# Early-fusion block: two six-column layer norm chains and two powers a turn instead of one twelve-column chain, with the engines' lists, the PSUM banks and the waits ordered anew

## The chip, the cores and the metric

One core of a Trainium2 chip runs the whole program. The metric is the device time of one execution in microseconds (us). Lower is better.

## The reference, cut to what matters

```
h = concat([token, patches @ W + b] + pos, txt)            # 128 sequences of L = 325 rows, D = 128
x = layernorm(h)                                           # first norm
key, query = tanh(x @ Wk + bk) * pi, tanh(x @ Wq + bq) * pi
total = gate * causal(phase products) + (1 - gate) * causal(position products)
h = h + x + (total / norm) @ Wo + bo
x = layernorm(h)                                           # second norm
scores = sigmoid(x @ gate_w.T); the best 2 of 64 experts of a row, 256 rows an expert at most
h = h + silu(x @ sw1) * (x @ sw3) @ sw2 + weighted results of the 2 experts
```

The causal sums are computed as masked products of 325 x 325 scores with the value rows.

## The kernel before, in words

The 128 sequences go through in 64 pairs. There are two stages.

**First stage.** Every engine runs its own list once a turn; a turn starts one pair, and a list works on pairs of several ages (`p1` is the pair of one turn ago, `p4` of four). The loop is written out for all 64 turns, with some turns more for filling and emptying. Semaphores alone order the engines among each other; where both the producer and the consumer are on VectorE a semaphore is waited on too. The names that the text needs are:

- TensorE: `token` (patch product, L859), `token_rows` (L875), `transpose_1` and `transpose_2` (L992, L955: the normalised rows of the first and the second norm become columns), `values` (L1016), `angles` (L1023), `gates` (L867), `scores` (L897), `position_out` (L919), `phase_out` (L936), `project` (L1007), `logits` (L972), `logit_rows` (L999), `shared_1a`, `shared_1b`, `shared_3a`, `shared_3b` (L966, L978, L982, L962), `counts` (L906 to L912), `shared_out` (L883).
- ScalarE: `turn_columns_0`, `_1`, `_2` (L620: the patches of the next pair are reordered), `image_rows` (L681), `normal_1` (L703), `normal_2` (L690), `columns_1` and `columns_2` (L722, L697: they empty the banks of the two transposes), `angles` (L733), `distance` (L739), `waves` (L745, L746), `weighted_halves` (L753, L754), `gate` (L761), `logit_columns` (L710), `logit_rows` (L727), `shared_silu` (L715), `score_parts` (L767, L768).
- VectorE: bn_stats of the rows, the moments, masks, residuals, the two best experts of a row, and the slots in which its two rows are stored.
- GpSimd: `scatter`, twelve indirect DMAs a pair that write its rows into their experts' slots (L570), and the power -0.5 of the norms' variances (`rstd`, L556).
- SyncE: it issues all other DMAs: images, the spreading of the reordered patches, text rows, stores.

The norms of a turn are done in one chain of VectorE: `moments` (three instructions), `square`, `total`, `scaled`, each on 128x12. Columns 0 to 5 are the first norm of `p1`, columns 6 to 11 the second norm of `p3` (`BEHIND = 2` shifts its number). GpSimd then takes the power of all twelve, and `bias_scale` makes the biases.

PSUM has eight banks. A TensorE function waits until the function that used its bank last has been emptied.

**Second stage.** When all slots are written, 32 pairs of experts are worked through.

Of the kernel before, what the change touches and what calls it, by code (L numbers as in the profile page):

```python
# [18 lines left out]
D = 128  # L19
# [7 lines left out]
TILE = 128  # L27
# [77 lines left out]
BEHIND = 2  # L105


class Pair:
# [16 lines left out]
    def runs(self, more=0):  # L125
        return 0 <= self.c < PAIRS + more
# [80 lines left out]
def program(nc, t, out, slots_d):  # L207
    ctx = ExitStack()
    with ctx:
# [47 lines left out]
        neg_half = sb("neg_half", [128, 4 * NT])  # L257
# [9 lines left out]
        st = sb("st", [128, 2, 4 * NT, 6])  # L267
        ms = sb("ms", [128, 2, 4 * NT])
        dm = sb("dm", [128, 4 * NT])
        m2 = sb("m2s", [128, 4 * NT])  # L270
        dd = sb("dd", [128, 4 * NT])
        vs = sb("vs", [128, 4 * NT])
        ve = sb("ve", [128, 2, 4 * NT])
        rs = sb("rs", [128, 2, 4 * NT])
        nb = sb("nb", [128, 2, 4 * NT])
# [11 lines left out]
        h2 = sb("h2", [128, 2, 2 * NT, D])  # L287
        xs = sb("xs", [128, 4, 2 * NT, ROW])
# [38 lines left out]
        def part(*shape):  # L327
# [45 lines left out]
        names = """pe_tok pe_th pe_tx pe_k pe_v pe_g pe_sc pe_pf pe_pa0 pe_pa1 pe_ta0 pe_ta1 pe_tx2 pe_f1a  pe_lgt  pe_f3b pe_lg pe_wo pe_o  # L373
            v_ht  v_st1 v_mm v_dd v_vs v_ve v_nb v_v v_ma v_mb v_w v_u v_tot v_hb  v_h2 v_st2
             v_max v_lohi v_imax v_idx v_hot v_both v_bp v_cnt v_pick v_place v_over v_slot v_fin
              v_sg  v_sinv 
            a_d0 a_d1 a_d2 a_h a_xh a_xt a_th a_abs a_sin a_qs a_g a_x2 a_x2t a_lgt a_sl a_lg a_small
            p_rs""".split()
# [23 lines left out]
        def _(sp):  # L402
# [24 lines left out]
            def text(q):  # L427

                wait(sp, S["v_hb"], q, 2)
                txt = t["txt"][2 * q.c:2 * q.c + 2]  # L430
                sp.dma_start(h[:, q.u, :, 2, :], txt.rearrange("s p d -> p s d")).then_inc(s_txt[q.u], 16)
# [13 lines left out]
            def spread_1(q):  # L445

                sp.wait_ge(S["a_d1"], q.count())
                spread(q, 1)
# [14 lines left out]
            def body(k):  # L463
                n3 = k.back(-3)
                n2 = k.back(-2)
                n1 = k.back(-1)
                p3 = k.back(3)
                if n1.runs():
                    if not first(n1):
                        text(n1)  # L470
                empty_slots((k.c + 1) * 4 + 0)
                if n3.runs():
                    if not first(n3):
                        load(n3)
                empty_slots((k.c + 1) * 4 + 1)
                if p3.runs():
                    store(p3)
                empty_slots((k.c + 1) * 4 + 2)
                if n2.runs():
                    if not first(n2):  # L480
                        spread_2(n2)
                    if not first(n2):
                        spread_1(n2)
                    if not first(n2):
                        spread_0(n2)
                empty_slots((k.c + 1) * 4 + 3)
# [53 lines left out]
        def _(pool):  # L540
# [12 lines left out]
            def rstd(q):  # L553

                pool.wait_ge(S["v_ve"], q.count())
                g.tensor_tensor(out=rs[:, q.u], in0=ve[:, q.u], in1=neg_half[:, :], op=ALU.pow).then_inc(S["p_rs"], 1)  # L556
# [19 lines left out]
            def body(k):  # L576
                p4 = k.back(4)
                p8 = k.back(8)
                if p8.runs():
                    ready(p8)  # L580
                    scatter(p8, 0)
                    scatter(p8, 1)
                    scatter(p8, 2)
                if p4.runs(BEHIND):
                    rstd(p4)
                if p8.runs():
                    scatter(p8, 3)
                    scatter(p8, 4)
                    scatter(p8, 5)
            steps(body, 4, 8)  # L590
# [23 lines left out]
        def _(act):  # L614
# [13 lines left out]
            def turn_columns_1(q):  # L628

                wait_dma(act, s_spread[1], q, 2, 1)  # L630
                turn_columns(q, 1)

            def turn_columns_2(q):

                wait_dma(act, s_xin, q, 2 * C)
# [3 lines left out]
            def early(q, n):  # L639

                return (q.c, n) in ((0, 2), (0, 1), (0, 0))
# [36 lines left out]
            def image_rows(k):  # L678

                act.wait_ge(S["pe_th"], k.count())  # L680
                a.activation(h[:, k.u, :, 0:2, :], bank[:, 3, :].rearrange("p (s t d) -> p s t d", s=2, t=2),  # L681
                             ACT.Copy).then_inc(S["a_h"], 1)

            def normal_2(z):

                act.wait_ge(S["v_nb"], z.back(-BEHIND).count())
                wait_dma(act, s_scat, z, 4 * NT, 4)
                m = z.back(-BEHIND)
                for i in range(2 * NT):
                    ins = a.activation(xs[:, z.x, i, 0:D], h2[:, z.u, i, :], ACT.Identity,  # L690
                                       bias=nb[:, m.u, 2 * NT + i:2 * NT + i + 1], scale=rs[:, m.u, 2 * NT + i:2 * NT + i + 1])
                ins.then_inc(S["a_x2"], 1)

            def columns_2(z):

                act.wait_ge(S["pe_tx2"], z.count())
                a.activation(x2_t[:, :, :], bank[:, 1:3, 0:L], ACT.Copy).then_inc(S["a_x2t"], 1)  # L697

            def normal_1(k):

                act.wait_ge(S["v_nb"], k.count())
                for i in range(2 * NT):
                    ins = a.activation(xh[:, i, :], h[:, k.u, i // NT, i % NT, :], ACT.Identity,  # L703
                                       bias=nb[:, k.u, i:i + 1], scale=rs[:, k.u, i:i + 1])
# [7 lines left out]
            def shared_silu(z):  # L712

                act.wait_ge(S["pe_f1a"], z.count())
                a.activation(sl[:, :, :], bank[:, 0:2, 0:L], ACT.Silu).then_inc(S["a_sl"], 1)  # L715

            def columns_1(k):
# [4 lines left out]
                a.activation(x_t[:, :, :], bank[:, 1:3, 0:L], ACT.Copy).then_inc(S["a_xt"], 1)  # L722

            def logit_rows(z):

                act.wait_ge(S["pe_lg"], z.count())
                a.activation(lg[:, :, :].rearrange("p (s t) e -> p t s e", s=2),  # L727
                             bank[:, 6, 0:2 * NT * E].rearrange("p (t s e) -> p t s e", s=2, e=E), ACT.Copy).then_inc(S["a_lg"], 1)
# [19 lines left out]
            def weighted_halves(k):  # L748
# [6 lines left out]
                ins.then_inc(S["a_qs"], 1)  # L755

            def gate(k):

                act.wait_ge(S["pe_g"], k.count())
                wait(act, S["v_u"], k, 1)  # L760
# [9 lines left out]
            def body(k):  # L770
# [5 lines left out]
                if n1.runs():  # L776
                    if not early(n1, 2):
                        turn_columns_2(n1)
                if p4.runs():
                    score_parts(p4)  # L780
                if p2.runs():
                    weighted_halves(p2)
                if p4.runs():
                    shared_silu(p4)
                if n1.runs():
                    if not early(n1, 1):
                        turn_columns_1(n1)
                if p1.runs():
                    normal_1(p1)
                if p3.runs():  # L790
                    normal_2(p3)
                if p1.runs():
                    columns_1(p1)
                if k.runs():
                    image_rows(k)
                if p3.runs():
                    columns_2(p3)
# [3 lines left out]
                if p1.runs():  # L801
                    angles(p1)
                if p3.runs():
                    logit_columns(p3)
                if p1.runs():
                    distance(p1)
                if p3.runs():
                    logit_rows(p3)
                if p1.runs():
                    waves(p1)  # L810
                    gate(p1)
# [14 lines left out]
        def _(pe):  # L826
# [5 lines left out]
            for m in range(SHIFT):  # L832
                ins = tr(bank[0:KROWS, (4, 6)[m // 4], (m % 4) * D:(m % 4 + 1) * D], w_pad[:, m, :], ident)
            ins.then_inc(s_pre_pe, 1)
            pe.wait_ge(s_wload, 16 * N_W)
            tr(bank[:, 0, 0:TILE], pos_raw[:, 0, :], ident)
            tr(bank[:, 0, TILE:NIMG], pos_raw[0:T1, 1, :], ident[0:T1, 0:T1])
            tr(bank[:, 1, 0:E], gate_raw[:, :], ident[0:E, 0:E]).then_inc(s_pre_pe, 1)

            def position_products():  # L840
# [3 lines left out]
                mm(bank[:, 7, 0:L - TILE], feat[:, TILE:2 * TILE], feat[:, TILE:L], start=True, stop=False,  # L844
                   skip_group_check=True)
                mm(bank[:, 7, BELOW[1]:BELOW[1] + BELOW[2]], feat[:, NIMG:L], feat[:, 2 * TILE:L], start=False, stop=True,
                   skip_group_check=True).then_inc(s_pre_pe, 1)

            def token(k):
# [4 lines left out]
                wait(pe, S["a_g"], k, 2)  # L854
                if first(k):
                    pe.wait_ge(s_wtok, 1)
                for m in range(SHIFT):
                    r = slice(0, KROWS if m + (COPIES - 1) * SHIFT < P else KROWS - CP)
                    ins = mm(bank[:, 5, 0:2 * PATCHES], w_tok[r, m, :], xk[r, k.u, :, m, :],  # L859
# [3 lines left out]
            def gates(y):  # L863

                pe.wait_ge(S["v_v"], y.count())
                for s in range(2):
                    ins = mm(bank[:, 4 + s, 0:L], wg[:, :], x_t[:, s, :], start=True, stop=True)  # L867
                ins.then_inc(S["pe_g"], 1)

            def token_rows(k):  # L870

                pe.wait_ge(S["v_ht"], k.count())
                for s in range(2):
                    for i in range(2):
                        ins = tr(bank[:, 3, (2 * s + i) * D:(2 * s + i + 1) * D], h_t[:, s, i * TILE:(i + 1) * TILE], ident)  # L875
                ins.then_inc(S["pe_th"], 1)

            def shared_out(w):

                wait(pe, S["v_ht"], w, -4)  # L880
                for s in range(2):
                    for i, (t0, _) in enumerate(TILES):
                        ins = mm(bank[:, 4 + s, i * D:(i + 1) * D], su[:, s, t0:t0 + TILE], sw2[:, :], start=True, stop=True)  # L883
                ins.then_inc(S["pe_o"], 1)

            def scores(y):

                pe.wait_ge(S["a_qs"], y.count())
                pe.wait_ge(S["v_w"], y.count())
                wait(pe, S["a_sl"], y, 2)  # L890
                for i, (t0, _) in enumerate(TILES):
                    for s in range(2):
                        r = slice(64 * s, 64 * s + 64)
                        b = (6, 1)[s]
# [6 lines left out]
            def counts(w):  # L901

                pe.wait_ge(S["v_bp"], w.count())
                flat = both[:, :, :].rearrange("p t e -> p (t e)")
                n = 2 * NT + 1
                mm(bank[:, 0, 0:n * E], below[:, :], flat, start=True, stop=False)  # L906
                halves = bank[:, 0, 0:2 * NT * E].rearrange("p (j i e) -> p j i e", i=2, e=E)
                mm(halves[:, :, 1, :], ones[:, :], both[:, 0:2 * NT, :].rearrange("p (j i) e -> p j i e", i=2)[:, :, 0, :],
                   start=False, stop=False)
                for j in range(NT):  # L910
                    c = 2 * j + 2
                    ins = mm(bank[:, 0, c * E:n * E], ones[:, :], two[:, j:j + 1, :].to_broadcast([128, n - c, E]),  # L912
# [716 lines left out]
```

## Time and profile before

| | us |
|---|---|
| median of 3 runs (lowest, highest) | 1673.38 (1672.61, 1673.84) |
| the profiled execution: its time | 1672.14 |
| its span | 1670.3 |
| TensorE busy (share of the span) | 1475.3 (88%) |
| VectorE busy | 1425.8 (85%) |
| ScalarE busy | 1246.2 (75%) |
| GpSimd busy | 1231.8 (74%) |

The shares are means over both stages. A busy share of an engine says how much of the time it had work, not that its work was what the others waited for. GpSimd's time to issue an indirect DMA shows only in part: some 0.3 us ahead of each is not counted as busy.

### The profile page before, as it was taken

To read this page: it belongs to the slowest core of one execution; us is meant where nothing else is said; L and a number is where in the kernel's file an instruction comes from. 1 tells how busy PE (TensorE), PEld (TensorE's weight loads), DVE (VectorE), ACT (ScalarE), POOL (GpSimd) and SP (SyncE) were. 2 spreads that over 40 slices of the span, in tenths; PEclk is the share of its full clock that TensorE was granted. 3 is DMA by queue.
4 is the path that set the end of the run, shared out by engine and by line. 5 is a ranking of instruction groups with operands and counts; after the bars stand their busy time and mean duration, and the time that the engine had idled before them with its cause. 6 is when DMAs were issued, how large, how long until landed. Compare 5 with 4: busy or idle time off the path is not lost.

```text
span 1670.3 us, 30735 instructions
## 1 busy us (share of the span) xinstructions
PE 1475.3 (88%) x9222; PEld 1134.6 (68%) x9222; DVE 1425.8 (85%) x5700; ACT 1246.2 (75%) x2190; POOL 1231.8 (74%) x973
## 2 busy tenths in 40 slices
PE   2689999999999999999999999999999972776762
PEld 1467777777777777777777777777777751555551
DVE  3369999999999999999999999999999983786661
ACT  2699999999999999999999999999999740111110
POOL 0117878777878787778787878787777786688887
PEclk8899999999999999999999999999999995998885
DMA  9967776777676767666666676676675102576653
GB/s 154 243 155 146 149 148 142 139 134 129 125 124 122 121 115 117 114 113 114 117 118 118 118 118 118 117 115 115 112 115 103 43 17 62 96 117 93 103 81 34
DMA packets 259612, 193.58 MB, mean 116 GB/s; under 512 B 65049, under 2 KB 238932, under 8 KB 259448
## 3 DMA queue, kind: packets, MB, share of 16 engines
q1 hardware_dynamic: 206040, 172.87, 54.8%
q0 software_dynamic: 51200, 17.87, 9.3%
q10 hardware_dynamic: 2208, 0.89, 0.4%
q8 instruction: 74, 1.21, 0.4%
q14 instruction: 90, 0.74, 0.2%
HBM read 84.28 MB, written 83.73 MB: 101 GB/s over the span
## 4 chain that ended last, share of the span: by engine, by line
PE 63%; POOL 14%; issue 8%; DMA 5%; DVE 4%; ACT 3%; SPq 2%; POOLq 0%; DVEq 0%
PE bank L859 11%; POOL out_rows L603 10%; PE bank L936 7%; PE bank L919 6%; PE bank L1007 5%; PE bank L883 5%; POOL slot_rows L570 4%; PE bank L1016 4%; PE bank L897 4%; PE bank L867 3%; DMA img<-img 3%; PE bank L1023 2%; PE bank L992 2%; PE bank L955 2%; PE bank L982 2%
## 5 line engine op out<-in xcount | busy, mean ns | idle before, releaser
L570 POOL DMA_INDIRECT slot_rows<-xs,slot x768 | 877.9, 1143 | 276.6 <-issue 253.3
L620 ACT ACTIVATE img<-img 84x980 f32<-84x980 f32 x190 | 340.0, 1790 | 22.0 <-DMA img<-in_x 12.8
L859 PE MATMUL bank<-img,w_tok 126*128 126x392 f32 (+1 forms) x640 | 228.5, 505 | 32.9 <-DMA img<-img 27.3
L603 POOL DMA_INDIRECT out_rows<-img,etok x128 | 198.7, 1552 | 54.7 <-issue 35.7
L556 POOL TENSOR_TENSOR rs<-ve,neg_half 128x12 f32<-128x12 f32 x66 | 152.2, 2307 | 92.9 <-DVE ve L1236 88.2
L859 PEld LDWEIGHTS bank<-img,w_tok 126*128 126x128 f32 (+1 forms) x640 | 123.7, 195 | 120.3 <-DMA img<-img 25.7
L919 PEld LDWEIGHTS bank<-pos_a,v 128*128 128x128 f32 x768 | 139.8, 190 | 42.6
L690 ACT ACTIVATE xs<-h,nb,rs 128x128 f32<-128x128 f32 x384 | 154.1, 481 | 4.9 <-DVE nb L1241 4.9
L919 PE MATMUL bank<-pos_a,v 128*128 128x325 f32 (+2 forms) x768 | 155.6, 338 | 0.0
L703 ACT ACTIVATE xh<-h,nb,rs 128x128 f32<-128x128 f32 x384 | 154.0, 480 | 0.7 <-DVE nb L1241 0.7
L936 PE MATMUL bank<-a_t,v 128*128 128x325 f32 (+2 forms) x768 | 148.9, 343 | 0.3 <-DVE a_t L1295 0.3
L820 ACT ACTIVATE img<-bank 128x256 f32<-128x256 f32 x32 | 12.3, 384 | 175.7 <-PE bank L1085 175.7
L936 PEld LDWEIGHTS bank<-a_t,v 128*128 128x128 f32 x768 | 125.4, 190 | 21.8 <-DVE a_t L1295 0.5
L1113 PE MATMUL bank<-img,mate 128*128 128x128 f32 x504 | 77.1, 316 | 64.8 <-issue 64.8
L1113 PEld LDWEIGHTS bank<-img,mate 128*128 128x128 f32 x504 | 71.0, 225 | 71.6 <-issue 71.5
L1007 PEld LDWEIGHTS bank<-wo,tot 128*128 128x128 f32 x768 | 90.5, 191 | 32.6 <-issue 30.5
L697 ACT ACTIVATE x_t<-bank 128x650 f32<-128x650 f32 x64 | 45.7, 713 | 80.3 <-PE bank L955 80.3
L883 PE MATMUL bank<-sw,su 128*128 128x128 f32 x768 | 104.0, 286 | 0.0
L1007 PE MATMUL bank<-wo,tot 128*128 128x128 f32 x768 | 102.7, 284 | 0.5 <-DVE tot L1360 0.5
L897 PEld LDWEIGHTS bank<-kq 64*128 64x128 f32 x768 | 65.7, 186 | 50.1 <-issue 33.5
L1016 PE MATMUL bank<-wv,x_t 128*128 128x128 f32 x768 | 96.2, 275 | 0.8 <-ACT x_t L722 0.8
L883 PEld LDWEIGHTS bank<-sw,su 128*128 128x128 f32 x768 | 93.3, 196 | 0.0
(196 smaller groups left out, 3576.3 us busy)
## 6 DMA issues: line engine op xcount, KB each, us to landing
img<-in_x SPq DMA_DIRECT2D x384, 150.1 KB
img<-img SPq DMA_DIRECT2D x254, 160.8 KB
img<-img SPq DMA_DIRECT2D x128, 128.6 KB
out_rows<-fin SPq DMA_DIRECT2D x128, 128.0 KB
slot_rows<-xs,slot POOLq DMA_INDIRECT x768
slot_rows<-init_rows SPq DMA_DIRECT2D x16, 540.0 KB, 10.2
img<-slot_rows SPq DMA_DIRECT2D x32, 270.0 KB
h<-in_txt SPq DMA_DIRECT2D x64, 128.0 KB, 4.8
```

Of the source, the lines that this page charges most:

```text
L556: g.tensor_tensor(out=rs[:, q.u], in0=ve[:, q.u], in1=neg_half[:, :], op=ALU.pow).then_inc(S["p_rs"], 1)
L570: g.indirect_dma_start(out=slots_d, out_offset=bass.IndirectOffsetOnAxis(ap=slot[0:nt, q.x, r, part:part + 1], axis=0), in_=xs[0:nt, q.x, ...
L603: g.indirect_dma_start(out=out, out_offset=bass.IndirectOffsetOnAxis(ap=etok[:, q.load, m:m + 1], axis=0), in_=ysum[:, q.load, m, :], in_o ...
L620: a.activation(cols[:, b0:b0 + nb, :], raw[:, q.u, :].rearrange("p (t b) -> p b t", b=P)[:, b0:b0 + nb, :], ACT.Copy)\
L690: ins = a.activation(xs[:, z.x, i, 0:D], h2[:, z.u, i, :], ACT.Identity, bias=nb[:, m.u, 2 * NT + i:2 * NT + i + 1], scale=rs[:, m.u, 2 * ...
L703: ins = a.activation(xh[:, i, :], h[:, k.u, i // NT, i % NT, :], ACT.Identity, bias=nb[:, k.u, i:i + 1], scale=rs[:, k.u, i:i + 1])
L859: ins = mm(bank[:, 5, 0:2 * PATCHES], w_tok[r, m, :], xk[r, k.u, :, m, :], start=(m == 0), stop=(m == SHIFT - 1))
L883: ins = mm(bank[:, 4 + s, i * D:(i + 1) * D], su[:, s, t0:t0 + TILE], sw2[:, :], start=True, stop=True)
L919: ins = mm(bank[:, 6 + s, i * TILE:L], v[:, y.u, s, i, :], pos_a[:, BEGIN[i]:BEGIN[i + 1]], start=(i == 0), stop=(i == NT - 1))
L936: ins = mm(bank[:, 6 + s, i * TILE:L], v[:, y.u, s, i, :], flat[:, BEGIN[i]:BEGIN[i + 1]], start=(i == 0), stop=(i == NT - 1))
L1007: ins = mm(bank[:, s, i * D:(i + 1) * D], tot[:, s, t0:t0 + TILE], wo[:, :], start=True, stop=True)
L1016: ins = mm(bank[:, 4 + s, i * D:(i + 1) * D], x_t[:, s, t0:t0 + TILE], wv[:, :], start=True, stop=True)
```

## The change

The chain of twelve columns becomes two of six, each with its own tiles, semaphores and power; `BEHIND` goes. The first norm of pair k is now worked in turn k and the second norm of `p2` in the same turn. All four lists are in a new order, several functions are moved by a turn, nearly all PSUM banks are assigned anew, and so are the waits that guard them. SyncE's list is changed too. What is computed stays.

The parts of the diff that the prediction speaks of:

```diff
-            def moments(q):
-                wait(dve, S["v_st1"], q, 0)
-                wait(dve, S["v_st2"], q, 2)
-                TT(ms[:, q.u], st[:, q.u, :, 1], st[:, q.u, :, 4], ALU.add)
-                TT(dm[:, :], st[:, q.u, :, 1], st[:, q.u, :, 4], ALU.subtract)
-                TT(m2[:, :], st[:, q.u, :, 2], st[:, q.u, :, 5], ALU.add).then_inc(S["v_mm"], 1)
+            def moments_1(q):
+                dve.wait_ge(S["v_st1"], q.count())
+                TT(ms1[:, q.u], st1[:, q.u, :, 1], st1[:, q.u, :, 4], ALU.add)
+                TT(dm1[:, :], st1[:, q.u, :, 1], st1[:, q.u, :, 4], ALU.subtract)
+                TT(m21[:, :], st1[:, q.u, :, 2], st1[:, q.u, :, 5], ALU.add).then_inc(S["v_mm1"], 1)
...
+            def moments_2(q):
...
GpSimd
-                p4 = k.back(4)
-                p8 = k.back(8)
-                if p8.runs():
-                    ready(p8)
-                    scatter(p8, 0)
-                    scatter(p8, 1)
-                    scatter(p8, 2)
-                if p4.runs(BEHIND):
-                    rstd(p4)
-                if p8.runs():
-                    scatter(p8, 3)
-                    scatter(p8, 4)
-                    scatter(p8, 5)
+                if p6.runs():
+                    scatter(p6, 5)
+                if p5.runs():
+                    ready(p5)
+                    scatter(p5, 0)
+                    scatter(p5, 1)
+                    scatter(p5, 2)
+                    scatter(p5, 3)
+                if k.runs():
+                    rstd_1(k)
+                if p2.runs():
+                    rstd_2(p2)
+                if p5.runs():
+                    scatter(p5, 4)
...
TensorE
             def shared_1b(z):
-                wait(pe, S["v_h2"], z, -1)
-                mm(bank[:, 1, 0:L], sw1[:, :], x2_t[:, 1, :], start=True, stop=True)
+                pe.wait_ge(S["a_lg"], z.count())
+                mm(bank[:, 7, 0:L], sw1[:, :], x2_t[:, 1, :], start=True, stop=True).then_inc(S["pe_f1b"], 1)
...
             def logit_rows(z):
                 pe.wait_ge(S["a_lgt"], z.count())
+                wait(pe, S["v_v"], z, -2)
                 for i, (t0, _) in enumerate(TILES):
-                    ins = tr(bank[:, 6, i * TILE:(i + 1) * TILE], lg_t[:, t0:t0 + TILE], ident)
+                    ins = tr(bank[:, 7, i * TILE:(i + 1) * TILE], lg_t[:, t0:t0 + TILE], ident)
```

The lists of a turn after the change, with the age of the pair:

```
TensorE  phase_out_0(p2) transpose_1(p1) phase_out_1(p2) transpose_2(p3) values(p1) angles(p1) logits(p3)
         project(p2) token(k) gates(p1) logit_rows(p3) token_rows(k) shared_1a(p3) shared_1b(p3)
         shared_3a(p3) shared_3b(p3) scores(p1) counts(p4) position_out_1(p1) position_out_0(p1) shared_out(p3)
ScalarE  columns_2(p3) turn_columns_1(n1) turn_columns_2(n1) angles(p1) score_parts(p4) distance(p1)
         logit_columns(p3) waves(p1) weighted_halves(p1) logit_rows(p3) image_rows(k) gate(p1)
         shared_silu(p3) turn_columns_0(n1) normal_1(k) normal_2(p2) columns_1(k)
VectorE  shared_product(p4) scaled_2(p3) mask_1(p2) bias_scale_1(p1) mask_0(p2) score_inverse(p5)
         running(p5) bias_scale_2(p3) top_values(p4) weigh_position(p2) gate_weights(p5) pick(p5)
         low_high(p4) places(p5) over_full(p5) add_shared(p4) slots(p5) weigh_sets(p2) mix(p2)
         top_indices(p4) residual_bias(p2) score_reciprocal(p4) residual(p1) indices(p4) second_rows(p2)
         value_rows(p1) second_stats(p2) score_low(p4) token_sum(k) one_hot(p4) text_stats(k)
         moments_2(p2) score(p4) either(p4) image_stats(k) moments_1(k) score_sum(p4) square_1(k)
         total_1(k) square_2(p2) scaled_1(k) total_2(p2) block_pairs(p4)
SyncE    load(n3) spread_2(n2) store(p3) spread_1(n2) spread_0(n2) text(n2)
```

## Rows read from the trace of the kernel before

**Rows 1.** Windows view: length, then busy us (instructions) of PE, PEld, DVE, ACT, POOL; clock.

```profile
600.00:900.00 300.00, 300.00 (x1873) 232.07 (x1872) 288.83 (x1086) 277.22 (x488) 238.33 (x192) 1.00 0.69 116
```

**Rows 2.** Chain of waits, one turn: start us, us, what.

```profile
702.76 3.30 PE bank L859 x10
...
709.35 0.44 PE bank L875 x4
...
712.52 0.57 PE bank L955 x6
713.09 1.34 PE bank L1016 x12
...
718.63 1.06 PE bank L919 x6
...
722.49 0.55 PE bank L966 x2
723.04 3.29 PE bank L859 x10
```

**Rows 3.** Timeline of TensorE: start us, us, what.

```profile
813.74 0.73 PE L955 MATMUL bank<-const,xs 128*128 128x128 f32 x6
```

**Rows 4.** Timeline of ScalarE, one turn, in brackets idle time before and its releaser.

```profile
814.51 0.71 ACT L697 ACTIVATE x_t<-bank 128x650 f32<-128x650 f32 x1 [1.17 <-PE bank L955]
815.12 1.92 ACT L620 ACTIVATE img<-img 84x980 f32<-84x980 f32 x1
816.93 0.53 ACT L733 ACTIVATE ph_t<-bank,bkq 128x325 f32<-128x325 f32 x1
...
817.67 1.03 ACT L739 ACTIVATE ph_a<-ph_t,const 128x325 f32<-128x325 f32 x2
818.96 0.49 ACT L727 ACTIVATE lg<-bank 128x384 f32<-128x384 f32 x1 [0.26 <-PE bank L999]
819.35 0.83 ACT L745 ACTIVATE kq<-ph_a,half_pi 128x650 f32<-128x650 f32 x1
820.08 0.56 ACT L746 ACTIVATE kq<-ph_a,half_pi 128x325 f32<-128x325 f32 x1
...
821.22 1.54 ACT L620 ACTIVATE img<-img 84x784 f32<-84x784 f32 x1
...
822.99 0.56 ACT L753 ACTIVATE kq<-kq,wcol 32x325 f32<-32x325 f32 x1
...
825.30 0.71 ACT L715 ACTIVATE sl<-bank 128x650 f32<-128x650 f32 x1
```

**Rows 5.** Timeline of VectorE, the twelve-column chain and a later product.

```profile
801.83 0.16 DVE L1395 TENSOR_SCALAR hi<-top 128x12 f32<-128x12 f32 x1
801.90 0.16 DVE L1226 TENSOR_TENSOR dd<-dm 128x12 f32<-128x12 f32 x1
802.10 0.17 DVE L1231 SCALAR_TENSOR_TENSOR vs<-dd,m2s 128x12 f32<-128x12 f32 x1
...
804.50 1.02 DVE L1262 TENSOR_TENSOR hot<-const,xs 128x384 bf16<-128x384 f32 x2
```

**Rows 6.** Groups of GpSimd, 600 to 900 us: busy us, mean ns | idle before.

```profile
L570 POOL DMA_INDIRECT slot_rows<-xs,slot x177 | 204.0, 1152 | 60.4 <-issue 58.9 <-DVE slot L1338 1.5
```

**Rows 7.** Timeline of GpSimd: a small copy of the set-up, a power.

```profile
13.63 0.21 POOL L550 COPY init_rows<-const 128x8 f32<-128x8 f32 x1
...
802.60 2.30 POOL L556 TENSOR_TENSOR rs<-ve,neg_half 128x12 f32<-128x12 f32 x1
```

**Rows 8.** Timelines of TensorE and GpSimd where the first stage fills and empties.

```profile
50.56 5.53 PE L859 MATMUL bank<-img,w_tok 126*128 126x392 f32 x10 [20.59 <-DMA img<-img]
...
1312.74 3.46 PE L859 MATMUL bank<-img,w_tok 126*128 126x392 f32 x10
...
1323.44 0.97 POOL L570 DMA_INDIRECT slot_rows<-xs,slot  x1 [0.66 <-issue]
...
1412.47 0.98 POOL L570 DMA_INDIRECT slot_rows<-xs,slot  x1 [0.30 <-issue]
```

More of the change, by code:

```diff
@@ L123, in x, with runs @@
         return self.c % 4
[L125 to L126 removed]
+    def runs(self):
+        return 0 <= self.c < PAIRS
     def count(self):
@@ L474, in body @@
                         load(n3)
+                empty_slots((k.c + 1) * 4 + 0)
+                if n2.runs():
+                    if not first(n2):
+                        spread_2(n2)
                 empty_slots((k.c + 1) * 4 + 1)
@@ L775, in body @@
                 p4 = k.back(4)
[L776 to L784, printed above, removed]
+                if p3.runs():
+                    columns_2(p3)
                 if n1.runs():
@@ L787, in body @@
                         turn_columns_1(n1)
+                    if not early(n1, 2):
+                        turn_columns_2(n1)
                 if p1.runs():
-                    normal_1(p1)
+                    angles(p1)
+                if p4.runs():
+                    score_parts(p4)
+                if p1.runs():
+                    distance(p1)
                 if p3.runs():
-                    normal_2(p3)
+                    logit_columns(p3)
                 if p1.runs():
-                    columns_1(p1)
+                    waves(p1)
+                    weighted_halves(p1)
+                if p3.runs():
+                    logit_rows(p3)
                 if k.runs():
                     image_rows(k)
+                if p1.runs():
+                    gate(p1)
                 if p3.runs():
-                    columns_2(p3)
+                    shared_silu(p3)
                 if n1.runs():
@@ L800, in body @@
                         turn_columns_0(n1)
[L801 to L811, printed above, removed]
+                if k.runs():
+                    normal_1(k)
+                if p2.runs():
+                    normal_2(p2)
+                if k.runs():
+                    columns_1(k)
             steps(body, -1, 4)
@@ L1068, in body @@
                     logits(p3)
+                if p2.runs():
+                    project(p2)
+                if k.runs():
+                    token(k)
+                    if first(k):
+                        position_products()
+                if p1.runs():
+                    gates(p1)
+                if p3.runs():
+                    logit_rows(p3)
+                if k.runs():
+                    token_rows(k)
+                if p3.runs():
+                    shared_1a(p3)
+                    shared_1b(p3)
+                    shared_3a(p3)
+                    shared_3b(p3)
+                if p1.runs():
+                    scores(p1)
+                if p4.runs():
+                    counts(p4)
+                if p1.runs():
+                    position_out_1(p1)
+                    position_out_0(p1)
+                if p3.runs():
+                    shared_out(p3)
             steps(body, 0, 4)
```

403 lines of the change are left out of this document (209 added, 194 removed).

## The prediction, made before the changed kernel had run

> **What bounds the kernel now.** I read four views. The windows view first: from 600 to 900 us TensorE is busy 300.00 of 300, VectorE 288.83, ScalarE 277.22, GpSimd 238.33, at full clock [rows 1]. So TensorE's work sets the turn, and the others are close behind. The chain of waits then gives the turn: `token` (L859) starts at 702.76 and again at 723.04, 20.28 us later, and each piece between is TensorE's, with no wait in it [rows 2]. Hence a new order can't make a full turn shorter; it can only lose, or save at the two ends. The reader should look next for what each list needs of 20.28 us without its waits:
>
> - VectorE: 288.83 / 300 x 20.28 = 19.53 busy [rows 1]; the rest are waits and latencies.
> - ScalarE: 18.74 busy [rows 1]; it waits 1.17 for the second transpose's columns and 0.26 for the logit rows [rows 4].
> - GpSimd: twelve DMAs of 1.152 [rows 6], eleven gaps of about 0.30 [rows 8], one power of 2.30 [rows 7] and some 0.3 around it: 13.82 + 3.3 + 2.3 + 0.3 = 19.7. It looks 79% busy but has only some 0.6 to spare.
>
> **The change part by part.**
>
> *Seven more small instructions on VectorE.* An independent small one starts 0.07 after the one before it (801.83, 801.90), one that waits for the one before it 0.20 (801.90, 802.10) [rows 5]. Seven chain instructions at 0.08 are 0.56; exposed latencies stay about the same, as others are laid between (`score_sum`, `square_2`, `total_2`). 19.53 + 0.56 = 20.1, below 20.28. Bounds: 0.5 (all hidden latency) and 7 x 0.20 = 1.4 (all exposed), which would give 20.9. I take 0.56, as the new list has one bare pair (`square_1`, `total_1`) where the old had two. The cover is 0.2 at a 20.28 turn; without it the excess adds to the turn directly.
>
> *Two powers of six for one of twelve.* No row has a power of 128x6. Bounds: half of 2.30, 1.15, if only columns count; 2.30, if they don't. The small copy of 128x8 took 0.21 in all [rows 7], so what an instruction costs by itself is at most about that, and (2.30 - 0.2) / 12 = 0.175 a column gives 0.2 + 6 x 0.175 = 1.25. I take 1.25: GpSimd then needs 19.7 - 2.3 + 2 x 1.25 + 0.1 = 20.0. By the upper bound it would need 22.1.
> The Trainium skill (GPSIMD Engine Reference, Architecture) says that each of eight cores owns 16 partitions at 16 lanes, and that one instruction costs a dispatch of tens of cycles. By that, 128 lanes take one column at a time and the power is all but proportional to the columns: 1.2 or so, and the same sum.
> Behind the powers wait the scatters. They have the slots of `p5` early enough if the turn is 20.0 or more.
>
> *ScalarE's list and the wait of `shared_1b`.* This is what I find on the path. In the new list ScalarE empties the columns of `transpose_2` (`columns_2`), and ten functions later `logit_rows`; TensorE's `shared_1b` now writes bank 7, which `logit_rows` has to empty first (`a_lg`). Between those two points TensorE has work of its own, and the question is which side is longer.
>
> TensorE: from the end of the issue of `transpose_2` to `shared_1b` it runs `values`, `angles`, `logits`, `project`, `gates` and `logit_rows`, which stood side by side before, from 713.09 to 718.63: 5.54; `token` 3.30; `token_rows` 0.44; `shared_1a` 0.55 [rows 2]. Together 9.83. The six transposes take 0.57 until `values` starts [rows 2], but their last result is there 0.73 after they began (813.74 to 814.47) [rows 3], and ScalarE starts 0.04 later [rows 4]. So it starts 0.20 into these 9.83.
>
> ScalarE, start to start [rows 4]: `columns_2` 0.61 (814.51 to 815.12); `turn_columns_1` with `angles` and `logit_columns` 2.55 (815.12 to 817.67); `turn_columns_2` with `score_parts` 1.77 (821.22 to 822.99); `distance` 1.03 less 0.10 of overlap = 0.93; `waves` 0.73 (819.35 to 820.08) + 0.56 + 0.04, since `weighted_halves` now follows directly and waits for its end; `weighted_halves` 2.31 (822.99 to 825.30); `logit_rows` 0.49. Together 0.61 + 2.55 + 1.77 + 0.93 + 1.33 + 2.31 + 0.49 = 9.99. With 0.20 ahead and 0.05 to release TensorE: 10.24.
>
> So TensorE stands still for 10.24 - 9.83 = 0.41 at `shared_1b` once a turn, and the turn becomes 20.69. It can't be made up: the rest of the ring, `shared_1b` to the next `transpose_2`, is TensorE's own dense work. Bounds: 0.2 if the overlaps of ScalarE are each a few hundredths larger, 0.6 if the restart of TensorE costs a weight load more (0.1) and a few waits cost 0.1.
>
> *What waits behind it.* After `logit_rows` come `image_rows` and `gate`: `scores` gets `a_g` some 0.5 ahead of its new time, and `image_stats` gets its rows later than VectorE could take them. VectorE thus stands about 0.6 a turn there, which is just 20.69 - 20.1. `counts` then has its pairs some 0.3 ahead. The power of the first norm starts about 1.9 after `image_stats`; its result at 1.25 is there 0.3 before `bias_scale_1` wants it, and that of the second 0.6 before. `normal_2` ends about 0.7 before `transpose_2`. None of these adds.
>
> *SyncE.* The loads of images stand ahead of the spreads, and `store` between two spreads. Reordered columns of chunk 0 are ready some 11 us before their `token`, where 7 do now. Cost 0; if late, the next `token` is.
>
> *The ends.* From `token` of pair 1, held by a DMA until 50.56, to that of pair 63 at 1312.74 [rows 8] it takes 1262.2 for 62 turns, 4.5 more than 62 x 20.28. After: 62 x 20.69 = 1282.8, less what the first turns, in which `shared_1b` doesn't run yet, save: between 8 and -4, I take 2. That is +18.6. Emptying: the first scatter of pair 59 starts 10.7 after the last `token`, and GpSimd then works through to 1413.4 [rows 8]. By the new lists `slots(p5)` is some 16.6 after `token`, 6.6 later; of its three powers of 2.3 two of 1.25 stay, 4.3 less. +2.3. The second stage is not touched.
>
> Sum against the profiled execution: 1672.1 + 18.6 + 2.3 = 1693.0. The median of the runs is 1.2 above that execution: **1694**.
>
> **The rivals.**
>
> *A, forecast: ScalarE's stretch holds `shared_1b` 0.3 to 0.6 a turn.* From 62 x 0.3 = 18.6 with the ends at -8 + 2.3, which gives 1686, to 62 x 0.6 = 37.2 with the ends at -4, which gives 1706.
>
> *B, it doesn't hold, and the time is not longer.* The place is the same: if ScalarE's ten functions take under 9.58 in the new order, TensorE stays dense, and the turn is 20.28 to 20.35 (the next tightest ring, rows to `image_stats` to `counts`, allows 20.35). Then +0 to 4.3, with the ends from -8 to +5: 1667 to 1680. For it: ScalarE's overlaps differ from pair to pair by 0.1, and I have not seen these pairs side by side. Against: 0.41 is four times that.
>
> *C, a second ring.* VectorE at 1.4 more, or scatters that run slower in their new places (1.152 is a mean; one alone takes 0.97 [rows 8]), give a turn of 21.0 to 21.3: 62 x 0.7 to 1.0, 1706 to 1735. For it: VectorE and GpSimd have under 0.7 to spare. Against: that slack is there in each turn, not only on average.
>
> *D, the power doesn't shrink with its columns.* GpSimd needs 22.1, 62 x 1.8 = 112: about 1785. It decides from (20.69 - 17.5) / 2 = 1.6 a power.
>
> *E, the shared port.* In this trace `one_hot` (L1262), with both inputs from SBUF, starts at 804.50 while the power runs from 802.60 to 804.90, and takes 1.02 for two [rows 5, 7]; I see no blocking. If every power did block VectorE for its 1.25, 2.5 a turn would come on top of 20.1: 22.6, 62 x 2.3 = 143, about 1815. The Trainium skill (SBUF — State Buffer, Who interferes with whom) states such an exclusive lock between a GpSimd instruction that reads SBUF and one of VectorE with two SBUF inputs; this row speaks against it holding for the whole power.
>
> **How the numbers follow.** A 0.60, B 0.20, C 0.12, D 0.05, E 0.03. A measurement of this kernel tells 0.2% (3.3 us) from no change, so B splits into faster 0.09 and same 0.11; 0.01 of A's lower tail goes to same: faster 0.09, same 0.12, slower 0.79. The range must leave out D and E and most of C, and reach over B: 1668 to 1714. The likeliest case's own is 1686 to 1706.
>
> **What the changed profile would show.** Right: the windows view has PE at about 98% in mid-stage with a turn near 20.7; TensorE waits 0.4 a turn ahead of `shared_1b` for ScalarE's `logit_rows`; VectorE waits at `image_stats` for ScalarE; ScalarE's wait ahead of `columns_2` is still there, near 1 us; the power takes about 1.25. Wrong: PE at 100% (B); VectorE or GpSimd without waits and a turn over 20.9 (C, D); VectorE products that stretch while a power runs (E). The prediction fails above all if ScalarE's stretch is 0.4 shorter than summed.

## The result: slower by 1.7%, and the profile after

The changed kernel takes 1700.08 us (median of 8 runs, 1697.2 to 1709.98), the kernel before 1672.96 us on the same chip: a ratio of 1.017, 95% interval 1.015 to 1.019. The prediction was 1694, range 1668 to 1714. The profiled execution took 1699.54 us (span 1697.7), 27.4 more than that of before; the sum had given 20.9 more.

The windows view of the same stretch as in [rows 1], with the same columns:

```profile
600.00:900.00 300.00, 298.07 (x1838) 225.89 (x1837) 288.04 (x1187) 274.64 (x481) 231.78 (x205) 1.00 0.75 114
```

TensorE is no longer busy all the time, at a full clock still, and VectorE and GpSimd are busy for less of it than before. So no engine is full. The chain of waits says what closes the turn, where [rows 2] had TensorE alone (start, us, what):

```profile
703.63 0.50 ACT lg L739
704.17 0.82 PE bank L984 x2
...
714.28 0.58 PE bank L961 x6
...
715.49 3.40 ACT img L632 x2
718.88 0.42 ACT ph_t L745
...
724.26 0.50 ACT lg L739
724.80 0.81 PE bank L984 x2
```

L739 is `logit_rows` of ScalarE, L984 TensorE's `shared_1b`, L961 `transpose_2`. The ring is TensorE from `shared_1b` to `transpose_2`, then ScalarE from `columns_2` to `logit_rows`, which releases `shared_1b` again 20.63 after the last time. The timeline of ScalarE answers to [rows 4] (start, us, what, in brackets idle time before and its releaser):

```profile
797.38 0.71 ACT L708 ACTIVATE x_t<-bank 128x650 f32<-128x650 f32 x1 [0.91 <-PE bank L961]
797.99 3.40 ACT L632 ACTIVATE img<-img 84x980 f32<-84x980 f32 x2
801.29 0.51 ACT L745 ACTIVATE ph_t<-bank,bkq 128x325 f32<-128x325 f32 x1
...
806.76 0.49 ACT L739 ACTIVATE lg<-bank 128x384 f32<-128x384 f32 x1
```

From `columns_2` (L708) to the end of `logit_rows` it is 797.38 to 807.25, 9.87, with no wait in it. The timeline of TensorE at the same place:

```profile
801.30 3.46 PE L866 MATMUL bank<-img,w_tok 126*128 126x392 f32 x10
...
806.45 0.71 PE L971 MATMUL bank<-x_t,sw 128*128 128x325 f32 x2
807.31 0.81 PE L984 MATMUL bank<-x_t,sw 128*128 128x325 f32 x2
807.96 0.71 PE L988 MATMUL bank<-x_t,sw 128*128 128x325 f32 x2
...
821.94 3.46 PE L866 MATMUL bank<-img,w_tok 126*128 126x392 f32 x10
```

`shared_1a` (L971) issues for 0.55, to 807.00; `shared_1b` starts 0.31 later. From `token` to `token` it is 20.64. The waits view, 600 to 900 us (engine, what it waited for, then us in total, times, longest), names the same pair under the weight loads, and shows who waits behind it:

```profile
POOL rs L559 <- DVE ve L1240: 13.8, 14, 1.3
ACT x_t L708 <- PE bank L961: 12.8, 14, 0.9
PEld bank L984 <- ACT lg L739: 9.7, 15, 0.7
...
DVE st L1311 <- ACT h L693: 7.4, 15, 0.5
```

The first of these four is GpSimd waiting for the variances ahead of its first power, nearly 1 us a turn: it has time to spare, and so has VectorE, which waits 0.5 a turn for the image rows. The timeline of GpSimd, two powers of six columns where [rows 7] has one of twelve:

```profile
809.70 1.37 POOL L559 TENSOR_TENSOR rs<-ve,neg_half 128x6 f32<-128x6 f32 x1 [1.29 <-DVE ve L1240]
811.06 1.31 POOL L564 TENSOR_TENSOR rs<-ve,neg_half 128x6 f32<-128x6 f32 x1
```

And where the pipeline fills, the timeline of TensorE in the first turns:

```profile
53.15 4.39 PE L866 MATMUL bank<-img,w_tok 126*128 126x392 f32 x10
...
62.78 2.44 PE L901 MATMUL bank<-kq 64*128 64x325 f32 x12 [3.71 <-ACT gt L770]
65.15 4.07 PE L924 MATMUL bank<-pos_a,v 128*128 128x325 f32 x12
...
84.20 1.32 PE L901 MATMUL bank<-kq 64*128 64x325 f32 x12 [3.70 <-ACT gt L770]
```

`scores` (L901) waits 3.7 in each of the first two turns for ScalarE's `gate` (L770). What holds `gate` is in the timeline of ScalarE:

```profile
52.19 1.28 ACT L745 ACT_TABLE_LOAD   x1
...
55.09 1.28 ACT L757 ACT_TABLE_LOAD   x1
...
60.63 1.28 ACT L770 ACT_TABLE_LOAD   x1
61.93 0.80 ACT L770 ACTIVATE gt<-bank,bg_half 128x650 f32<-128x650 f32 x1
```

Three loads of a function table (ScalarE's table of the functions it computes) lie between `columns_1` and the first `gate`. Eight of them lie between 52 and 109 us, and none later in the first stage.

The 27.4 us split like this, from the starts of `token` and of the last scatter:

| part | before | after | difference | in the sum |
|---|---|---|---|---|
| start to `token` of pair 1 | 50.56 | 53.15 | +2.6 | 0 |
| 62 turns, to `token` of pair 63 | 1262.2 | 1284.5 | +22.3 | +18.6 |
| from there to the last scatter | 99.7 | 101.0 | +1.3 | +2.3 |
| rest (second stage) | 259.6 | 260.9 | +1.3 | 0 |

Of the 62 turns the first three take 60.3 before and 67.5 after; the other 59 take 1201.9 and 1217.0, which is 20.63 each after.

### The profile page after: what moved, and what is told of

It is laid out like the page before. It is cut to its first block, busy times and chain, and to the rows that moved or that the text cites. A ratio compares the mean times of both kernels' runs of the same rounds, so it can differ in the third digit from the quotient of the medians.

```text
span 1697.7 us, 31172 instructions
## 1 busy us (share of the span) xinstructions
PE 1488.1 (88%) x9222; PEld 1124.6 (66%) x9222; DVE 1444.3 (85%) x6132; ACT 1254.0 (74%) x2190; POOL 1216.5 (72%) x1035
## 4 chain that ended last, share of the span: by engine, by line
PE 39%; ACT 33%; POOL 12%; issue 11%; DMA 3%; DVE 1%; ACTq 1%; SPq 0%; POOLq 0%; DVEq 0%
ACT img L632 12%; POOL out_rows L615 9%; PE bank L924 8%; PE bank L942 8%; PE bank L889 5%; PE bank L901 5%; ACT kq L766 4%; ACT ph_a L751 3%; POOL slot_rows L578 3%; PE bank L984 3%; ACT kq L757 3%; ACT kq L765 2%; PE bank L998 2%; PE bank L961 2%; PE bank L967 2%
## 5 line engine op out<-in xcount | busy, mean ns | idle before, releaser
L578 POOL DMA_INDIRECT slot_rows<-xs,slot x768 | 843.5, 1098 | 245.2 <-issue 239.0
L632 ACT ACTIVATE img<-img 84x980 f32<-84x980 f32 x190 | 334.6, 1794 | 13.5 <-DMA img<-in_x 13.5
L866 PE MATMUL bank<-img,w_tok 126*128 126x392 f32 (+1 forms) x640 | 225.0, 499 | 5.4 <-DMA img<-img 5.4
L559 POOL TENSOR_TENSOR rs<-ve,neg_half 128x6 f32<-128x6 f32 x64 | 87.4, 1365 | 163.6 <-DVE ve L1240 163.3
L866 PEld LDWEIGHTS bank<-img,w_tok 126*128 126x128 f32 (+1 forms) x640 | 118.3, 193 | 79.7 <-issue 9.6
L942 PE MATMUL bank<-a_t,v 128*128 128x325 f32 (+2 forms) x768 | 156.1, 339 | 0.0
L942 PEld LDWEIGHTS bank<-a_t,v 128*128 128x128 f32 x768 | 130.4, 190 | 21.3
L924 PEld LDWEIGHTS bank<-pos_a,v 128*128 128x128 f32 x768 | 127.8, 194 | 23.9 <-issue 1.6
L828 ACT ACTIVATE img<-bank 128x256 f32<-128x256 f32 x32 | 12.3, 383 | 177.1 <-PE bank L1092 177.1
L889 PE MATMUL bank<-sw,su 128*128 128x128 f32 x768 | 99.5, 279 | 0.5 <-DVE su L1405 0.4
L901 PEld LDWEIGHTS bank<-kq 64*128 64x128 f32 x768 | 66.2, 188 | 46.8 <-issue 27.7
L901 PE MATMUL bank<-kq 64*128 64x325 f32 (+2 forms) x768 | 85.8, 356 | 8.1 <-ACT gt L770 8.1
L1022 PEld LDWEIGHTS bank<-wv,x_t 128*128 128x128 f32 x768 | 92.1, 194 | 1.1 <-ACT x_t L733 1.1
```

The lines of the kernel that those rows point to most:

```text
L578: g.indirect_dma_start(out=slots_d, out_offset=bass.IndirectOffsetOnAxis(ap=slot[0:nt, q.x, r, part:part + 1], axis=0), in_=xs[0:nt, q.x, ...
L632: a.activation(cols[:, b0:b0 + nb, :], raw[:, q.u, :].rearrange("p (t b) -> p b t", b=P)[:, b0:b0 + nb, :], ACT.Copy)\
L866: ins = mm(bank[:, 0, 0:2 * PATCHES], w_tok[r, m, :], xk[r, k.u, :, m, :], start=(m == 0), stop=(m == SHIFT - 1))
L889: ins = mm(bank[:, s, i * D:(i + 1) * D], su[:, s, t0:t0 + TILE], sw2[:, :], start=True, stop=True)
L901: ins = mm(dst, kq[r, y.u, 0, t0:t0 + TILE], kq[r, y.u, 1, i * TILE:L], start=(i < 2), stop=(i != 1), skip_group_check=True)
L924: ins = mm(bank[:, 5 + s, i * TILE:L], v[:, y.u, s, i, :], pos_a[:, BEGIN[i]:BEGIN[i + 1]], start=(i == 0), stop=(i == NT - 1))
```

## The experiments

There are nine kernels, seven of them derived from the changed kernel and two from the kernel before. Each was timed beside the kernel before, whose median was between 1672.2 and 1673.7. Ratios are to that kernel.

### Is it the wait at `shared_1b`, and what comes after it?

**`turn_columns_2` moved out of the stretch**, from between `columns_2` and `angles` to behind `shared_silu` on ScalarE:

```
 if not early(n1, 1):
     turn_columns_1(n1)
-if not early(n1, 2):
-    turn_columns_2(n1)
...
 shared_silu(p3)
+if not early(n1, 2):
+    turn_columns_2(n1)
```

> Theory (ScalarE's stretch from columns_2 to logit_rows holds shared_1b): 1.45 us leave the stretch of 9.87, so TensorE never waits at shared_1b and the turn falls from 20.64 to 20.28 to 20.35; 60 turns x 0.29 to 0.36 = 17 to 22 us less than the changed kernel, about 1678 to 1683. Rival 1 (the fourteen small instructions or the two powers set the turn): the turn stays 20.64, 1697 to 1701. Rival 2 (a second ring, the rows for image_stats and the pairs for counts, lies close behind): a turn of 20.5, about 1692.

Measured: 1697.11 us (1694.69 to 1698.32), ratio 1.0146 (1.0125 to 1.0167). The expectation missed. The wait at `shared_1b` is gone, but from 600 to 900 us TensorE is busy only 293.73, and turns of 20.23 to 20.5 stand beside turns of 21.4 to 21.7. The time alone would also fit rival 1, that nothing changes; the trace doesn't, as the turn is no longer 20.63. The chain of waits around 700 us (SPq is SyncE's queue) runs through a different ring:

```profile
702.84 1.45 ACT img L632
704.31 0.79 SPq L442
...
705.94 0.55 SPq L465
...
709.07 0.75 SPq L442
...
709.85 6.98 DMA img<-img
...
716.88 3.56 PE bank L866 x10
```

The moved function (L632) ends at 704.29, and the issue of `spread_2` (L442) follows. SyncE's list has `spread_2` first, which waits for it, and then `store` (L465), `spread_1` and `spread_0`; each issue takes 0.4 to 0.8. The last of them is issued at 709.81, its transfer takes 7 us, and `token` (L866) waits for it. My "SyncE: cost 0" held for the order in which it was said; it doesn't hold for this one.

**The same with SyncE's list put in the order in which the columns are ready:**

```
+def spread_1(q):
+    sp.wait_ge(S["a_d1"], q.count())
...
-spread_2(n2); store(p3); spread_1(n2); spread_0(n2)
+spread_1(n2); store(p3); spread_2(n2); spread_0(n2)
```

> The run with turn_columns_2 late, and SyncE's list mended to it: spread_1 with its own wait first, spread_2 behind store. Theory (in that run spread_2 stood in SyncE's list waiting for the late columns, and store, spread_1 and spread_0 behind it, so token waited for its DMA): the wait of token is gone or small, turn 20.28 to 20.4, about 1678 to 1687. Rival (the transfers are late whatever the order): the turn stays near 20.6, 1694 to 1698.

Measured: 1676.45 us (1673.18 to 1679.63), ratio 1.0016 (1.0006 to 1.0026). That is below the 1678 to 1687 of the theory. No wait for a DMA is left in mid-stage, TensorE is busy 300.00 of 300, and the turn is 20.23, less than the 20.28 that the theory took for the floor. So the 1.3% between these two ratios, some 21 us, lay in the order of one queue.

**`turn_columns_1` ahead of `columns_2`**, which also takes it out of the stretch (half of its 1.8 us then lie in the 0.9 for which ScalarE waited for `transpose_2`, and `columns_2` starts later by the rest):

```
-columns_2(p3)
 if not early(n1, 1):
     turn_columns_1(n1)
+columns_2(p3)
```

> The changed kernel with turn_columns_1 ahead of columns_2 on ScalarE, in the 0.9 us that ScalarE waits there; SyncE's waits keep their order, since turn_columns_2 stays where it is. Theory: 1.81 us leave the stretch, columns_2 starts up to 0.8 later, so the ring is 1.0 shorter than 20.64 and TensorE's own 20.28 is the turn again: 60 x 0.36 = 21 us less, about 1677 to 1682. Rival (another ring at 20.5 to 20.6, as the two runs with a late turn_columns_2 and a late shared_1b had): 1690 to 1698.

Measured: 1677.45 us (1675.61 to 1678.9), ratio 1.0025 (1.0014 to 1.0037). One function moved by one place gives back some 23 of the 27 us, with all the rest of the change in place. Windows view, 600 to 900 us, and the chain of waits of one turn by line:

```profile
600.00:900.00 300.00, 300.00 (x1866) 230.63 (x1865) 293.74 (x1199) 278.08 (x487) 246.99 (x208) 1.00 0.78 116
```

```profile
by line: POOL slot_rows L578 57.7%; issue 39.8%; POOL rs L559 2.5%; POOL rs L564 2.2%; POOLq L578 0.9%
```

TensorE reads 300.00 of 300, and yet the chain names GpSimd alone, whose twelve scatters, two powers and gaps now fill the turn: its wait ahead of the first power, 13.8 us in 300 in the changed kernel, is all but gone. But TensorE has no wait either. Its timeline, where the changed kernel has 0.86 from `shared_1a` to `shared_1b` and 0.65 from there to `shared_3a`:

```profile
813.42 0.71 PE L972 MATMUL bank<-x_t,sw 128*128 128x325 f32 x2
813.97 0.71 PE L985 MATMUL bank<-x_t,sw 128*128 128x325 f32 x2
814.52 0.71 PE L989 MATMUL bank<-x_t,sw 128*128 128x325 f32 x2
```

Both steps are 0.55 here. From start to start the other functions take what they take in the changed kernel, to 0.01 or so, and 20.64 - 0.31 - 0.10 is 20.23, the turn. TensorE's own list in the new order thus explains the turn as well as GpSimd does. The scatters are not of a fixed length (groups view, 600 to 900 us, the changed kernel and this one):

```profile
L578 POOL DMA_INDIRECT slot_rows<-xs,slot x175 | 192.8, 1102 | 54.6 <-issue 54.6
L578 POOL DMA_INDIRECT slot_rows<-xs,slot x178 | 207.3, 1165 | 53.1 <-issue 53.1
```

At 1.102 a scatter GpSimd would have some 0.7 to spare in this turn. Which of the two engines holds it is not shown.

**`shared_1b` put last of the four shared products**, on TensorE (with one more wait on `v_fin`, as `shared_3a` now meets the bank earlier):

```
 shared_1a(p3)
-shared_1b(p3)
 shared_3a(p3)
 shared_3b(p3)
+shared_1b(p3)
```

> shared_1b goes behind shared_3b in TensorE's list. Theory: its wait for logit_rows is covered by 1.1 us of other matmuls, but shared_3b now comes 0.6 earlier and meets the end of image_rows (807.74 in the changed kernel's trace against 807.60 by TensorE's list), so a stall of 0.1 to 0.25 stays there: turn 20.4 to 20.5, about 1687 to 1693. Rival (VectorE or GpSimd sets the turn): no change, 1697 to 1701.

Measured: 1697.33 us (1696.23 to 1698.72), ratio 1.0148 (1.0129 to 1.0167); the turn is 20.56. It missed by more than 4 us, and the time alone would fit the rival; the chain of waits says otherwise:

```profile
702.05 0.50 ACT h L693
...
702.59 0.81 PE bank L967 x2
...
712.14 0.58 PE bank L961 x6
```

`shared_3b` (L967) now waits for `image_rows` (L693), the function that follows `logit_rows` on ScalarE. ScalarE's part of the ring is longer by its 0.50, TensorE's part from the waiting product on is shorter by the 0.55 of `shared_3a`, and the ring as a whole is shorter by 0.07. A ring through a whole list isn't opened by shifting the point where it is met by one place.

**The stretch made longer**: a copy of one more bank half into an unused tile in `logit_columns`.

```
+a.activation(pad[:, :], bank[:, 2, 0:L], ACT.Copy)
```

> One more copy of the same size as logit_columns (128x325, 0.32 start to start) stands in ScalarE's stretch, its output is not used. Theory: each turn grows by 0.32 to 0.35, so 60 turns make 19 to 21 us, about 1719 to 1721; TensorE's wait at shared_1b grows from 0.3 to 0.6. Rival (ScalarE isn't on the path; it waits 0.9 and 0.56 a turn and can absorb a copy): no change, 1697 to 1702.

Measured: 1719.71 us (1719.46 to 1721.53), ratio 1.0285 (1.0266 to 1.0304). The chain of waits has the copy as a piece of 0.33, and the wait under the weight loads has grown from 9.7 to 13.7 us in 300:

```profile
709.82 0.33 ACT pad L722
```

```profile
PEld bank L986 <- ACT lg L741: 13.7, 14, 1.0
```

59 turns take 1236.9 in place of 1217.0, 0.34 more each. What is added to this stretch is added to the turn, one for one.

### Is it the split itself?

**Before, with every instruction of the chain as two of six columns and the power as two**, lists and banks as they were:

```
-TT(dm[:, :], st[:, q.u, :, 1], st[:, q.u, :, 4], ALU.subtract)
+for c in (slice(0, 2 * NT), slice(2 * NT, 4 * NT)):
+    TT(dm[:, c], st[:, q.u, c, 1], st[:, q.u, c, 4], ALU.subtract)
...
-g.tensor_tensor(out=rs[:, q.u], ..., op=ALU.pow)
+for half in (slice(0, 2 * NT), slice(2 * NT, 4 * NT)):
+    g.tensor_tensor(out=rs[:, q.u, half], ..., op=ALU.pow)
```

> The kernel before with its old lists, but each instruction of the twelve-column chain done as two of six columns and the power as two of 128x6. Theory: VectorE needs 20.1 and GpSimd 19.7 - 2.3 + 2 x 1.34 + 0.1 = 20.2 of a 20.28 turn, so nothing or little is lost: 1672 to 1679. Rival (the split itself costs the 27 us, whatever the order): about 1700.

Measured: 1674.83 us (1672.51 to 1676.77), ratio 1.0015 (1.0005 to 1.0024). The windows view, 600 to 900 us, and the timeline of GpSimd:

```profile
600.00:900.00 300.00, 300.00 (x1870) 231.95 (x1869) 293.38 (x1196) 277.70 (x490) 236.23 (x207) 1.00 0.68 115
```

```profile
702.54 2.66 POOL L557 TENSOR_TENSOR rs<-ve,neg_half 128x6 f32<-128x6 f32 x2 [0.23 <-DVE ve L1245]
```

VectorE is busy (293.38 - 288.83) / 300 x 20.28 = 0.31 longer a turn, the two powers take 2.66 where one took 2.30, and the turn stays 20.28. The split costs engines that had room.

### What do the first turns cost?

**Before, with one function called early**: a Silu of one column in the set-up, right behind its two Sin calls.

```
+a.activation(warm_2[:, :], neg_half[:, 0:1], ACT.Silu)
```

> The kernel before with one Silu on a spare tile in the set-up. Its table also serves Tanh and Sin (no load is seen after the first Silu at 111 us), so the eight loads of 1.28 us from 61 us on become one early. Theory: ScalarE sets the pace while the stage fills, and 3.8 to 9 us are saved: 1663 to 1669. Rival (the first turns wait for their images): 1671 to 1674.

Measured: **1660.84 us** (1657.07 to 1664.81), ratio 0.9936 (0.992 to 0.9953). It is the fastest kernel here, and it gained more than expected. The timeline of ScalarE, set-up and then the same place as above (L735 and L747 are `angles` and `waves`):

```profile
27.62 1.28 ACT L678 ACT_TABLE_LOAD   x1
28.91 0.20 ACT L678 ACTIVATE warm<-neg_half 128x1 f32<-128x1 f32 x1
...
59.53 0.53 ACT L735 ACTIVATE ph_t<-bank,bkq 128x325 f32<-128x325 f32 x1
60.09 1.02 ACT L741 ACTIVATE ph_a<-ph_t,const 128x325 f32<-128x325 f32 x2
61.15 0.84 ACT L747 ACTIVATE kq<-ph_a,half_pi 128x650 f32<-128x650 f32 x1
```

All eight loads in the turns are gone, for one that is added at 27.62: the table that is loaded for this Silu also serves the tanh, the sine and the rest. The 62 turns from `token` of pair 1 take 1249.9 in place of 1262.2. That `token` starts at 48.59 (before: 50.56), but most of these 2 us are not the Silu's: already the first reordering of an image on ScalarE, which waits for a DMA, starts at 32.21 in place of 33.87. The profiled execution was also the fastest of four, 1657.07, so it shows more than the median gained.

**The changed kernel with `turn_columns_1` first and the early Silu:**

> Both edits on the changed kernel: turn_columns_1 first, and the early Silu. Theory: the turn of 20.28, and of the 7 us that the first turns lost against before, where the table loads of 1.28 lie in ScalarE's stretch, 5 to 9 come back: 1669 to 1677. Rival: the loads are hidden, as in the run without them, 1677 to 1682.

Measured: 1667.45 us (1665.35 to 1671.26), ratio 0.9975 (0.9964 to 0.9987); 10.0 less than without the Silu, a little more than the 5 to 9 expected, from a turn of 20.23.

**The changed kernel with the early Silu alone.** The edit is the one line above.

> The changed kernel with one Silu of one column in the set-up, its lists as they are. Theory: the time that the prediction missed lies in the first turns, where TensorE waits for a gate function that stands behind table loads of 1.28 us each. Without the loads the steady turn stays 20.63 to 20.65 with its wait at shared_1b, the three turns from the token of pair 1 take some 57 in place of 67.4, so that the first turns save about what the prediction gave them (62 turns in 1272 to 1278 in place of 1284.5), and the time is 10 to 12 lower than that of the changed kernel, 1686 to 1690. Rival: TensorE's waits in the first turns come from the new order of ScalarE's list and the loads lie beside them; then less than 3 is saved and the time stays at 1694 or above.

Measured: 1689.35 us (1688.27 to 1690.9), ratio 1.0095 (1.0081 to 1.011). The timeline of TensorE in the first turn:

```profile
60.55 1.32 PE L903 MATMUL bank<-kq 64*128 64x325 f32 x12 [1.75 <-ACT gt L772]
61.81 2.43 PE L926 MATMUL bank<-pos_a,v 128*128 128x325 f32 x12
```

The wait for `gate` is 1.75 in place of 3.71. The three first turns take 57.4 in place of 67.5, the other 59 take 1217.0 as they did, and TensorE is busy 298.21 of 300 in mid-stage. So the two costs are separate: one each turn at `shared_1b`, one in the first three turns through table loads.

## Why the prediction was right, and where its sum was not

**The place and the turn: right.** The changed kernel lost at the place named. ScalarE's stretch was summed as 9.99 and is 9.87: the two functions of reordering with the score parts take 3.50 in place of 1.81 + 1.77, and the other pieces are a hundredth or two shorter or the same. TensorE's own side is 807.31 - 797.18 - 0.31 = 9.82, summed as 9.83. The wait is 0.31 (0.41), the turn 20.63 (20.69). `shared_1b` itself takes 0.10 longer from start to start than without the wait (0.65, 0.55); the prediction had such a restart only in its upper bound. The longer stretch of one experiment and the shorter one of two others move the turn as the ring says, so this is shown, not only argued.

**The floor: too high by 0.05.** That a new order can't make a full turn shorter took TensorE's 20.28 as fixed. The three kernels with the new lists in which `shared_1b` doesn't wait (`turn_columns_1` first, the same with the Silu, the mended order of SyncE) run at 20.23 to 20.24; the functions of TensorE take a few hundredths more or less by what stands beside them.

**Rival B**, that it doesn't hold, fell for this kernel, and two experiments show its world: 1676 and 1677, inside its 1667 to 1680.

**VectorE: twice too high.** Seven small instructions were to add 0.56 of busy time; busy time a turn rose from 19.53 to 288.04 / 300 x 20.63 = 19.81, by 0.28. That they follow at 0.08 is true (the chain's first three start at 808.68, 808.77 and 808.85). Where the other half went is not shown; a small instruction counts as busy for 0.16, so one that starts in the tail of another adds little. It waits 0.5 at the image rows (0.6).

**The power: right in kind, low by 0.09.** 1.37 and 1.31, against 1.25 by a fixed part of 0.2. From 2.30 for twelve and 1.34 for six it is 0.16 a column and 0.38 fixed. Rival D is out: the power shrinks.
The Trainium skill (GPSIMD Engine Reference, Architecture) gives 128 lanes in all and a dispatch of tens of cycles, from which I estimated 1.2; the rows have a larger fixed part than that, and they decide.

**Rival E**: no product of VectorE stretched, neither in the changed kernel nor where only the split was made, and its busy time rose by 0.3 and not by 2.5. `bias_scale_1`, with both inputs in SBUF, starts at 811.33 in the changed kernel, inside the second power, and takes 0.15.

**GpSimd: need summed as 20.0.** With `turn_columns_1` first it is full at 20.24: 12 x 1.165 for the scatters, 2.69 for two powers and 3.58 of gaps (53.1 / 300 x 20.24); I had 13.82, 2.5 and 3.7. In the changed kernel it has 0.9 a turn to spare. Rival C, a second ring, didn't come at the 21.0 that it was given; whether GpSimd or TensorE holds the turn at 20.24 is open. Two more rings stood just behind the first: that of `image_rows`, 0.07 shorter, and SyncE's queue once `turn_columns_2` moves.

**The ends: the failed step.** It was "less what the first turns, in which `shared_1b` doesn't run yet, save: between 8 and -4, I take 2". With 62 x 20.63 = 1279.1 the turns took 1284.5, so the first turns didn't save 2 but lost 5.4, outside the bounds. The kernel before loses 1262.2 - 62 x 20.28 = 4.8 there (the prediction has 4.5), and I had explained it with nothing. It is a saving and a loss: by the experiments with an early Silu, the table loads and the lower clock that goes with them cost 1262.2 - 1249.9 = 12.3 in the kernel before and 1284.5 - 1274.4 = 10.1 in the changed one, and without them the turns come to 62 x 20.28 - 7.4 and 62 x 20.63 - 4.7. Of the 12.3 some 1.5 lie in single long turns far behind the last load, which the early Silu need not have removed. The first turns do save (4.7, mostly because functions of later pairs don't run yet), and I left out what that stands against. Eight rows with ACT_TABLE_LOAD between 61 and 113 us were in the trace of the kernel before, in a stretch of which the sum used only the first `token`. This term is off by +7.4; the shorter turn takes 3.7 back.

**Start, emptying, second stage: small misses.** The first `token` of all starts 0.8 later (22.26, 21.49), and that of pair 1 now stands behind `values` and `angles` of pair 0 in TensorE's list, and those wait for the first norm (`transpose_1` at 46.86); +2.6 where I had 0. Emptying took 1.3 in place of 2.3. The second stage took 1.3 more; nothing in it was changed, and what this comes from stays open.
+2.6 + 7.4 - 3.7 - 1.0 + 1.3 = 6.6, the 27.4 - 20.9 = 6.5 by which the sum was short.

Rival A's upper price has a slip of sign: with 4 lost at the start and 2.3 of emptying, 62 x 0.6 gives 1717, not 1706.

## What to carry to other kernels

In a kernel whose lists run against each other, find for each wait the ring that it closes, and sum each engine's stretch between the two ends of the ring in the new order, back to back: here a dozen durations of the old trace gave the new turn to 0.06 us, while the shares of busy time didn't show it. Then do the same sum for the next two rings before repairing the first, as a function moved out of one list's stretch can hold a whole queue behind it. And read the first turns as a stage of its own, table loads included: here one call of one column in the set-up took 12 us off the kernel before, and no order of the lists tried here did so without it.

## What the runs showed of the hardware

- A table load takes 1.28 us, and how many there are hangs on which function is called first: one early load for a Silu takes the place of eight in the turns, and no other follows it in the program. In the changed kernel the load ahead of `gate` costs 1.31 in all (`image_rows` ends at 60.62, `gate` starts at 61.93). The Trainium skill (ScalarE: Activation LUTs, What ACT_TABLE_LOAD costs) has the same 1283 ns for the load, and another 1.38 us for a drain, which the trace doesn't show here. Its section on table sets (Table sets: the hidden batching unit) says that functions are loaded in named sets and are best called set by set; by that rule the trace agrees, with one set for all that follows the early Silu.
- A stall costs more than its length where the clock falls in it or behind it. The windows view from 60 to 70 us, of the changed kernel and of the same with the early Silu (the granted clock is the last number but two):

```profile
60.00:70.00 10.00, 7.22 (x29) 5.70 (x30) 4.10 (x16) 6.87 (x11) 1.33 (x1) 0.66 0.70 235
```

```profile
60.00:70.00 10.00, 9.13 (x62) 7.48 (x63) 6.42 (x18) 6.54 (x10) 1.33 (x1) 1.00 0.95 285
```

  After the wait of 3.71 TensorE runs in part at its lower level, 1.2 GHz: `scores` takes 2.44 and `position_out` 4.07, against 1.32 and 2.43 behind the wait of 1.75. That is 2.8 us on top of the 2.0 by which the waits differ. In the second turn `scores` is back at 1.32 behind its wait of 3.70, and `position_out` takes 4.10.
- GpSimd can be full at a busy share of 82%: 246.99 of 300 with `turn_columns_1` first, where each scatter has a gap of 0.30 ahead of it. The busy time of an indirect DMA isn't fixed: its mean is 1.102 in the changed kernel and 1.165 here.
